# Attention scores: sum, leaky score, difference and lowered fade formed on VectorE, node tiles laid out by ScalarE

**Profiler page.** How to read it: one execution, slowest core, us unless ns; L and a number is a source line. 1 busy time by engine, 2 the same in 40 slices (tenths; PEclk the granted TensorE clock), 3 DMA queues, 4 the chain that set the end, 5 groups by cost and what they waited for, 6 DMA issues and landing times. The chain is left out here.

```text
span 4574.5 us, 48169 instructions
## 1 busy us (share of the span) xinstructions
PE 2791.3 (61%) x12639; PEld 2211.0 (48%) x12639; DVE 2124.7 (46%) x3794; ACT 981.3 (21%) x2015; POOL 2591.5 (57%) x2731
## 2 busy tenths in 40 slices
PE   5333434343333333434558899958788888858998
PEld 4333333333333333334447644446666666646665
DVE  8522222224222222224635344457777778764444
ACT  2110111111001101112323322223333333314222
POOL 6577777776777777774520142067777777741000
PEclk9655556666555556666679999978888888876999
DMA  3422222212222222212233355344444444430000
GB/s 105 105 53 53 53 53 53 53 53 73 53 53 53 53 53 53 53 53 93 76 118 105 106 217 193 161 147 140 135 140 140 137 138 140 139 104 21 16 16 24
DMA packets 200818, 409.81 MB, mean 90 GB/s; under 512 B 51764, under 2 KB 125124, under 8 KB 193637
## 3 DMA queue, kind: packets, MB, share of 16 engines
q0 software_dynamic: 102016, 246.46, 19.9%
q1 hardware_dynamic: 84868, 153.14, 9.6%
q10 hardware_dynamic: 13664, 6.91, 0.6%
HBM read 305.56 MB, written 104.44 MB: 90 GB/s over the span
## 5 line engine op out<-in xcount | busy, mean ns | idle before, releaser
L640 POOL DMA_INDIRECT ring<-t_gcn,idx x1564 | 1476.1, 944 | 531.5 <-issue 476.1
L697 PE MATMUL psum<-ring,big 128*128 x3328 | 756.1, 419 | 1236.3 <-SPq L648 1221.4
L697 PEld LDWEIGHTS psum<-ring,big 128*128 128x128 f32 x3328 | 703.9, 321 | 1288.5 <-issue 1288.4
L1521 POOL DMA_INDIRECT xs_ring<-t_msg,idx x832 | 796.0, 957 | 380.4 <-issue 252.8
L719 DVE TENSOR_TENSOR big<-big,psum 128x1024 f32 x208 | 254.0, 1221 | 1448.4 <-PE psum L697 1440.0
L667 ACT COPY psum<-zero_sum 128x1024 f32<-128x1024 f32 x208 | 211.0, 1015 | 1760.2 <-DVE big L719 1742.8
L1644 PE MATMUL psum<-xs_ring,a_hot 128*128 128x264 f32 x1456 | 407.5, 440 | 0.0
L1644 PEld LDWEIGHTS psum<-xs_ring,a_hot 128*128 128x128 f32 x1456 | 330.6, 227 | 75.0
L1409 PE MATMUL psum<-big,a_xnt 128*128 128x512 f32 x784 | 354.9, 596 | 0.5 <-ACT a_xnt L1381 0.5
L1314 POOL DMA_INDIRECT a_back<-t_y,m_addr x98 | 97.9, 999 | 438.4 <-POOLq L1118 279.6
L217 DVE TENSOR_TENSOR big<-dloc,psum 128x1024 f32<-128x1024 f32 x208 | 252.4, 1214 | 6.4 <-PEq L622 3.8
(11 more groups left out here) (407 smaller groups left out, 4242.2 us busy)
## 6 DMA issues: line engine op xcount, KB each, us to landing
t_msg<-a_rows SPq DMA_DIRECT2D x49, 1056.0 KB, 3.9
a_near<-t_near SPq DMA_DIRECT2D x52, 512.0 KB, 4.6
ring<-t_gcn,idx POOLq DMA_INDIRECT x1564, 2.5
m_xin<-t_tok SPq DMA_DIRECT2D x105, 128.0 KB, 2.1
t_y<-m_yb SPq DMA_DIRECT2D x105, 128.0 KB, 2.0
xs_ring<-t_msg,idx POOLq DMA_INDIRECT x832
xs_ring<-in_x SPq DMA_DIRECT2D x7, 896.0 KB, 11.0
t_xs<-xs_ring SPq DMA_DIRECT2D x7, 896.0 KB, 6.4
```

The source lines that it names most:

```text
L640: g.indirect_dma_start(out=ring[:, p % HALF_RING * 8 + j, :], out_offset=None, in_=t_gcn[conv], in_offset=bass.IndirectOffsetOnAxis(ap=idx ...
L697: m = t.matmul(sums(q)[:, to[j], :], hot[q % 2][:, j, :], ring[:, at[j], :], start=False, stop=j == 7, skip_group_check=True)
L1521: g.indirect_dma_start(out=ring[:, slot, :, :].rearrange("p h c -> p (h c)"), out_offset=None, in_=t_msg, in_offset=bass.IndirectOffsetOnA ...
```

**Timings so far.**

| | before |
|---|---|
| time, median of 3 runs (us) | 4578.12 (4577.88 to 4579.26) |
| the profiled execution (us) | 4576.28 |
| its span (us) | 4574.5 |
| mean granted TensorE clock, share of full speed | 0.744 |
| busy, TensorE / VectorE / ScalarE / GpSimd (us) | 2791.3 / 2124.7 / 981.3 / 2591.5 |
| attention gathers (L1521), first and last start (us) | 2998.3, 4046.5 |
| of 3500 to 4000 us: TensorE / VectorE / ScalarE / GpSimd busy (us) | 404.62 / 397.30 / 162.88 / 378.77 |

**Task.**

```python
h_all = jnp.einsum('nf,rof->rno', x, W).reshape(r, n, h, d)
h_src = h_all[edge_type, src]
h_dst = h_all[edge_type, dst]
scores = jnp.einsum('ehd,hd->eh', h_src, attn_src) + jnp.einsum('ehd,hd->eh', h_dst, attn_dst)
scores = jnp.where(scores > 0, scores, NEG_SLOPE * scores)      # NEG_SLOPE = 0.2
amax = jnp.maximum(jax.ops.segment_max(scores, dst, num_segments=n), 0.0)
w = jnp.exp(scores - amax[dst])
denom = jax.ops.segment_sum(w, dst, num_segments=n) + 1e-12
w = w / denom[dst]
out = jax.ops.segment_sum(h_src * w[..., None], dst, num_segments=n)
```

**Change tried.** The sum of source and destination score, formed before by two TensorE products with the identity into one bank, is a VectorE addition of the edge-major tiles; the leaky score is formed there too (`a_score_of`), then turned by TensorE and copied by ScalarE. The difference of score and segment maximum is a VectorE subtraction before the turn in place of a second product with a negated identity. One is taken off the fade by VectorE in place of a second product with a row of minus ones. ScalarE copies the eight node tiles of `sdst` that a group of dots needs to `a_laid`, so TensorE reads them at fixed addresses. The waits follow.

```diff
@@ -1556,8 +1553,13 @@
                             if h == 0:
                                 a.wait_ge(s_near[n % 2].sem, s_near[n % 2].base + n // 2 * 16 + 16)
                             a.activation(flat, near[n % 2][:, h * 8 * P:(h + 1) * 8 * P], ACT.Abs, bias=minus_p[:]).then_inc(s_upright.sem, 1)
-                            a.wait_ge(s_upright.sem, s_upright.base + 2 * q + 1)
+                            a.wait_ge(s_upright.sem, s_upright.base + 3 * q + 1)
                             a.activation(flat, flat, ACT.Relu, bias=unit[:], scale=-1.0).then_inc(s_upright.sem, 1)
+                            node_of = [a.alloc_register(f"a_anode{q}_{j}") for j in range(8)]
+                            a.load(node_of, nrow[0:1, q * 8:q * 8 + 8])
+                            for j in range(8):
+                                m = a.copy(laid[h][:, j, :], sdst[:, a.snap(node_of[j], donate=True, min_val=0, max_val=NT - 1), :])
+                            m.then_inc(s_upright.sem, 1)
 
                         def soften(n):
                             a.wait_ge(s_cross.sem, cross(n, "diff"))
...
@@ -1582,9 +1584,7 @@
                                 soften(p)
                             if 0 <= k < NSB:
                                 a.wait_ge(s_cross.sem, cross(k, "sum"))
-                                if k:
-                                    a.wait_ge(s_chain.sem, chain(k - 1, "score"))
-                                a.copy(plain[:], ps[1][:, 0:P]).then_inc(s_plain.sem, 1)
+                                a.copy(scoret[:], ps[1][:, 0:P]).then_inc(s_turned.sem, 1)
                                 tables(k)
                             if f < NSB:
                                 upright(2 * f)
...
@@ -1603,23 +1603,20 @@
                                 a.copy(runs[:, 0, :, 0], ahead[:, :, SBS]).then_inc(s_carry.sem, 1)
                                 a.wait_ge(s_cross.sem, cross(k, "cols"))
                                 if k:
-                                    a.wait_ge(s_whole.sem, s_whole.base + 2 * k)
+                                    a.wait_ge(s_whole.sem, s_whole.base + 3 * k - 1)
                                 a.copy(cols[:], ps[1][:, 3 * P:3 * P + 2]).then_inc(s_cols.sem, 1)
 
                     @b.tensor
                     def _(t):
-                        node_of = [t.alloc_register(f"a_node{j}") for j in range(8)]
                         past_of = [t.alloc_register(f"a_past{j}") for j in range(8)]
 
                         def dot(q):
                             h = q % 2
-                            t.load(node_of, nrow[0:1, q * 8:q * 8 + 8])
-                            t.wait_ge(s_upright.sem, s_upright.base + 2 * q + 2)
+                            t.wait_ge(s_upright.sem, s_upright.base + 3 * q + 3)
                             if q >= 2:
                                 t.wait_ge(s_masked.sem, s_masked.base + q - 1)
                             for j in range(8):
-                                tile = t.snap(node_of[j], min_val=0, max_val=NT - 1)
-                                m = t.matmul(ps[2 + h][:, j * 64:(j + 1) * 64], hott[h][:, j, :], sdst[:, tile, :],
+                                m = t.matmul(ps[2 + h][:, j * 64:(j + 1) * 64], hott[h][:, j, :], laid[h][:, j, :],
                                              start=True, stop=True)
                             m.then_inc(s_dotted.sem, 1)
 
...
@@ -1652,21 +1649,15 @@
                         for k in range(-1, NSB + 1):
                             p, f = k - 1, k + 1
                             if p >= 0:
-                                t.wait_ge(s_whole.sem, s_whole.base + 2 * p + 2)
                                 if p:
                                     t.wait_ge(s_soft.sem, s_soft.base + 2 * p)
-                                t.matmul(ps[0][:, 0:P], scoret[:], ident[:], start=True, stop=False)
-                                t.matmul(ps[0][:, 0:P], seg[1][:], less[:], start=False, stop=True).then_inc(s_cross.sem, 1)
+                                t.wait_ge(s_whole.sem, s_whole.base + 3 * p + 3)
+                                t.transpose(ps[0][:, 0:P], scoret[:], ident[:]).then_inc(s_cross.sem, 1)
                             if 0 <= k < NSB:
-                                for h in range(2):
-                                    half = 2 * (k % RB) + h
-                                    t.wait_ge(s_row[half].sem, s_row[half].base + 128 * (k // RB + 1))
-                                t.wait_ge(s_picked.sem, s_picked.base + 2 * k + 2)
                                 if k:
                                     t.wait_ge(s_cols.sem, s_cols.base + k)
-                                t.matmul(ps[1][:, 0:P], ring[:, slots(k), :, HD].rearrange("p j h -> p (j h)"), ident[:], start=True, stop=False)
-                                t.matmul(ps[1][:, 0:P], edst[k % 2][:].rearrange("p j h -> p (j h)"), ident[:],
-                                         start=False, stop=True).then_inc(s_cross.sem, 1)
+                                t.wait_ge(s_chain.sem, chain(k, "score"))
+                                t.transpose(ps[1][:, 0:P], score_of[:].rearrange("p j h -> p (j h)"), ident[:]).then_inc(s_cross.sem, 1)
                             if p >= 0:
                                 message(2 * p)
                             if 0 <= k < NSB:
...
@@ -1678,10 +1669,9 @@
                             if p >= 0:
                                 message(2 * p + 1)
                             if 0 <= k < NSB:
-                                t.wait_ge(s_fade.sem, s_fade.base + k + 1)
+                                t.wait_ge(s_chain.sem, chain(k, "less"))
                                 t.wait_ge(s_hot.sem, s_hot.base + 2 * k + 1)
-                                t.matmul(ps[7][:, P:P + HEADS], hot[k % 2][0:1, 0, :], fade[:], start=True, stop=False)
-                                t.matmul(ps[7][:, P:P + HEADS], hot[k % 2][0:1, 0, :], minus[:], start=False, stop=True)
+                                t.matmul(ps[7][:, P:P + HEADS], hot[k % 2][0:1, 0, :], fade[:], start=True, stop=True)
                                 t.transpose(ps[1][:, 3 * P:3 * P + 1], left[:].rearrange("a j h -> a (j h)"), ident[0:1, 0:1])
                                 t.transpose(ps[1][:, 3 * P + 1:3 * P + 2], right[:].rearrange("a j h -> a (j h)"),
                                             ident[0:1, 0:1]).then_inc(s_cross.sem, 1)
...
@@ -1719,19 +1709,24 @@
                                             ALU.mult).then_inc(s_masked.sem, 1)
                             v.wait_ge(s_masked.sem, s_masked.base + q + 1)
                             if n >= 2:
-                                v.wait_ge(s_cross.sem, cross(n - 2, "sum"))
+                                v.wait_ge(s_chain.sem, chain(n - 2, "score"))
                             v.tensor_reduce(edst[n % 2][:, 8 * h:8 * h + 8, :], prod[:].rearrange("p s r h -> p s h r"),
                                             AX, ALU.add).then_inc(s_picked.sem, 1)
 
                         def score(n):
-                            v.wait_ge(s_plain.sem, s_plain.base + n + 1)
+                            for h in range(2):
+                                half = 2 * (n % RB) + h
+                                v.wait_ge(s_row[half].sem, s_row[half].base + 128 * (n // RB + 1))
+                            v.wait_ge(s_picked.sem, s_picked.base + 2 * n + 2)
+                            v.tensor_tensor(edst[n % 2][:], edst[n % 2][:], ring[:, slots(n), :, HD], ALU.add).then_inc(s_chain.sem, 1)
                             if n:
-                                v.wait_ge(s_cross.sem, cross(n - 1, "diff"))
-                            v.scalar_tensor_tensor(scoret[:], ps[1][:, 0:P], 0.2, plain[:], ALU.mult, ALU.max).then_inc(s_chain.sem, 1)
+                                v.wait_ge(s_cross.sem, cross(n - 1, "sum"))
+                            v.wait_ge(s_chain.sem, chain(n, "whole"))
+                            v.scalar_tensor_tensor(score_of[:], edst[n % 2][:], 0.2, edst[n % 2][:], ALU.mult, ALU.max).then_inc(s_chain.sem, 1)
 
                         def within_steps(n):
                             v.wait_ge(s_links[n % 3].sem, s_links[n % 3].base + n // 3 * 16 + 16)
-                            v.wait_ge(s_chain.sem, chain(n, "score"))
+                            v.wait_ge(s_turned.sem, s_turned.base + n + 1)
                             v.tensor_tensor_scan(seg[0][:], sameb[n % 3][:, 0:P], scoret[:], 0.0, ALU.mult, ALU.max).then_inc(s_chain.sem, 1)
                             v.wait_ge(s_chain.sem, chain(n, "fwd"))
                             v.tensor_tensor_scan(seg[1][:, ::-1], sameb[n % 3][:, 1:LINK][:, ::-1], seg[0][:, ::-1], 0.0,
...
@@ -1761,9 +1756,15 @@
                         def whole_segments(n):
                             v.wait_ge(s_cols.sem, s_cols.base + n + 1)
```

(30 more changed lines are left out.)

**Effect.** New time over old: 1.0052, so slower.

The changed kernel takes 4603.16 us (4601.53 to 4603.88, 8 runs) against 4578.51 us of the kernel before, timed beside it: ratio 1.0052, 95% interval 1.0042 to 1.0063, 24.65 us slower. Forecast were 4628 us in a range of 4582 to 4675.

What follows compares the result with a forecast made beforehand. GpSimd's gathers bound the attention loop at 20.02 us a batch; VectorE, with 0.14 us free, would exceed that by 1.0 us, times 51 about 50 us. Predicted: 4628 us, 8 in 10 between 4582 and 4675.

Steps and rivals of the forecast that it cites:

- Gathers set the pace before: Attention loop: GpSimd sends gathers one after another, the loop turns at their pace, 20.02 us a batch; less TensorE work wins nothing.
- Other engines have only 0.14 us of room: Attention loop: VectorE's circle from TensorE finding a batch's rows to the next first weighting's end takes 19.88 us, 0.14 free.
- The fade as largest term: Before VectorE's mask: eight ScalarE copies (1.6 us) delay the fade, then VectorE subtracts one (0.15 us): 0.9 to 1.2 us late.
- The score's path at no cost: Score sum on VectorE, transposition, copy: messages start as late as now, since four TensorE passes and their 1.2 us go.
- The difference, 0.3 us less 0.15: VectorE ahead of the exponent: the difference adds about 0.3 us; a 0.1 to 0.2 us wait for TensorE's dots disappears.
- The sum of terms: Attention loop: 1.0 + 0.3 - 0.15 - 0.14 = 1.0 us a batch, times 51 about 50 us; gathers wait for slots.
- After the last gather nearly nothing: Stretch from the last gather to the end of the kernel: nearly nothing changes.
- The strongest other side: Faster TensorE messages or overlapping copies keep VectorE within 20.02 us, gathers keep pace: 4577 us; chance of within 0.2%: 0.20.

**Why the prediction was right in direction and wrong in size.**

**What slowed the kernel.** The new path of the score is the main cause. With that path alone put into the kernel before it took 4593.22 us against 4579.35, 13.9 us more; with that path alone put back in the changed kernel it took 4578.85 us, as before. The old path let TensorE form the sum from gathered rows and picked scores; VectorE then did one operation. TensorE did not need the first weighting for it (VectorE weights the rows of a batch in two halves, and the messages of each half follow): its products started up to 0.75 us before the weighting ended, and the messages then followed 0.37 us after it. The new path sits in VectorE's list behind the first weighting. A sum and a leaky score come first, then TensorE transposes the score, and the messages stand behind that in TensorE's list, so they never start sooner than 1.9 us after the weighting's end. VectorE's own way to the scans did not grow: in the turn read in each trace it was 2.42 us before (2.02 of it waiting) and 1.69 now (1.00 of it waiting). It is the late messages that VectorE then waits for, 101.3 us in all, where it was 60.2 before. The kernel before: the turn in which the products start 0.75 us early, two lines of VectorE in another turn, and two of its waits between 2950 and 4200 us:

```profile
3806.60 2.28 DVE L1773 TENSOR_TENSOR xs_ring<-xs_ring,psum 128x2048 f32<-128x2048 f32 x1
...
3808.13 0.70 PE L1667 MATMUL psum<-ident,xs_ring 128*128 128x128 f32 x2 [2.84 <-DMA xs_ring<-t_msg,idx]
...
3809.25 0.39 PE L1640 MATMUL psum<-zeros 1*128 1x264 bf16 x1
...
3507.88 0.29 DVE L1730 SCALAR_TENSOR_TENSOR a_scoret<-psum,a_plain 128x128 f32<-128x128 f32 x1 [2.02 <-ACT a_plain L1587]
...
3508.28 0.42 DVE L1735 TENSOR_TENSOR_SCAN a_seg<-a_same,a_scoret 128x128 f32<-128x128 f32 x1
...
DVE a_scoret L1730 <- ACT a_plain L1587: 119.6, 52, 11.7
...
DVE big L1798 <- PE psum L1644: 60.2, 68, 4.9
```

The late start of the messages makes the loop of the other engines slower than the gathers' 20.1 us a turn: GpSimd waits 22.1 us for free slots, where it waited 0.3.

**Gathers set the pace before: right.** They started 1.257 us apart in the mean, 20.11 us a batch (the forecast had 20.02), and 73 us less work on TensorE brought nothing.

**Other engines have only 0.14 us of room: wrong for the kernel before.** The forecast counted from TensorE's products for the score to the end of the next weighting, but in the kernel before the next products for the score do not wait for that weighting. The room was larger: with difference, fade and copies added and the score as before, the first weighting ended 0.15 us (median) ahead of those products in place of 0.52, and the kernel lost nothing (4578.85 us). Nor does the loop of the other engines have a fixed length. It contains the first message group, and in the kernel before the 14 products that make up most of that group took from 3.75 to 5.37 us from one turn to another while the turns stayed at 20.1 us. Two turns of the kernel before:

```profile
3569.05 5.37 PE L1644 MATMUL psum<-xs_ring,a_hot 128*128 128x264 f32 x14
...
3589.29 3.81 PE L1644 MATMUL psum<-xs_ring,a_hot 128*128 128x264 f32 x14
```

Their length goes with the clock: 3.28 us at full clock, 4.30 in a stretch at a granted clock of 0.70, 4.92 at 0.63 and 5.78 at 0.55. With TensorE kept busy by unused products the changed kernel had turns of 19.0 us and took 4583.16 us in all, 20 us less than without them; the same products in the kernel before changed nothing (4578.60 us). So with the clock up even the changed loop has 1.1 us of room under the gathers, and the part of the group at half clock takes it. The granted clock of the changed kernel was 0.50 from 3516.2 to 3522.2 us; it fell within the 4.3 us in which TensorE was idle, and the group began before it rose. The page "TensorE: Matmul & The Clock Gate" of the Trainium skill, section "Loop structure matters more than you think", shows a loop whose product follows a long wait for a DMA and says that it runs at the lower clock. The trace agrees for a wait of 4.3 us for VectorE. That the idle time alone makes the clock fall is not shown: with the unused products TensorE was idle for 1.4 us ahead of the score and 0.8 behind it, and the clock still fell in most turns.

**The fade as largest term, 0.9 to 1.2 us a turn: the step that failed, in size and in kind.** It was put too high: the eight copies of 128x64 took 1.25 us together, 0.15 each from start to start, in place of 1.6, and no register work showed; in the turn read VectorE waited 0.33 us for the fade, and from the start of the one-hot's building to the mask it was 1.56 us in the median (1.26 to 1.71) in place of 1.13, so the mask came 0.43 us later in place of the forecast 0.9 to 1.2. And it was taken to be enough by itself. With fade, copies and difference changed but the score as before, the kernel took 4578.85 us, no loss at all. Behind the new score path it does count: with the fade's subtraction put back to TensorE the kernel took 4592.67 us, with the copies taken out 4593.95, so that either is worth about 10 us of the 24.65.

**The score's path at no cost ("the messages start as late as now"): wrong.** In one turn of each kernel, counted from TensorE's first product for the score to its first message product, it is indeed alike, 1.16 us before (3506.32 to 3507.48) and 1.11 after (3518.34 to 3519.45), but for another reason than given: the products that went had hidden a register load of 0.65 us, which now stands bare. What was left out is the 0.8 us ahead of it, from the weighting's end to TensorE's turn of the score: sum and leaky score on VectorE, which cannot begin before the weighting ends. The forecast set them against the products that went. Measured with this path alone: 13.9 us.

**The difference, 0.3 us less 0.15: about right, a little too high.** From the last segment scans to the weighting it was 2.92 us before and 2.95 now, in the median; the wait for the dots (0.20 us in the turn read) went as forecast.

**The sum of terms, 1.0 us a turn for 50 us: twice too large.** The turn grew by 0.52 us in the mean of all 51, by 0.61 without the last. That the forecast came within a factor of about two is in part luck: it put the fade where the score's path belongs. Terms did not add: with one of three different things undone (fade, copies, a bare register load) the turn was 20.50 us each time, with two of them 20.49. What each of them removed were three groups of long turns, about 10 us. In the other turns an earlier start of the messages was given back by a slower group: started 0.65 us sooner, the 14 products took 4.92 us in place of 4.27. The starts show that the turns settle at about 20.48 us. The turns of 19.0 us with the clock up show that the products at half clock, and not VectorE's operations, keep them from being shorter; what sets the exact value was not isolated.

**After the last gather nearly nothing: wrong by 5 us.** A loop that is slower than the gathers ends behind them, by as much as the ring allows. The score of the last batch started 14.8 us after the last gather in place of 6.9, and the time from that gather to the end was 533.4 us in place of 528.0. The kernel before had a late landing in that place, its last turn of 24.19 us, without which the difference would probably be larger. Kernels with a turn of 20.50 us pay it as fully (533.2 to 534.0) as the one with 20.71.

**The strongest other side,** that VectorE stays within the gathers' turn because messages run at the higher clock, named the right lever, but the clock did not stay up by itself. In the kernel with the unused products it did so in nine turns, and that kernel came to about 5 us over the one before.

**What to carry to other kernels.**

Work taken from an engine that waits buys nothing, and moving it to the engine whose list closes the circle costs even if the added operations take only 0.3 to 0.4 us each: ask what the old one could run beside, and what the new one must stand behind. Where TensorE idles in a loop, cost the products behind the wait at the granted clock of that stretch, not as a fixed number; what an earlier start gains can go in a slower group. And undo the parts both ways, alone in the old kernel and alone out of the new: here the score's path cost 14 us alone, all the rest nothing alone, and both together 25.

**What the runs showed that had not been expected.**

Useless work made a kernel faster: 13 unused products a turn took 20 us off the changed kernel (4603.16 to 4583.16), the granted clock of the whole run rising from 0.741 to 0.762. The mean clock alone does not tell the time, though: with the fade's subtraction and the register load both undone it was 0.725 and the kernel took 4592.66 us, as the kernels with one of the two undone did at 0.742. It matters which products the low clock meets.

A register load on TensorE is invisible while products are queued ahead of it and costs 0.65 us when they are gone: TensorE's idle time at the first message product was 34.6 us over 51 turns, and 0.2 us with the load moved ahead of the wait.

In the kernel with the unused products the clock fell in most turns although TensorE was idle for only 1.4 us ahead of the score's turn and 0.8 behind it. It was full up to 3517.30, and the message group that started at about 3518.40 took 5.7 us at 0.70:

```profile
3513.80:3517.30 3.50, 2.14 (x20) 1.00 0.42 112
3518.40:3524.10 5.70, 5.63 (x19) 0.70 0.43 113
```
